# FFN stage: silu by one tanh, separate gate and up signals, identity products in the third norm, GpSimd's low parts behind x_n

### What is the reference?

```python
def dequantize(imatrix, scales, zeros, group_size, out_dtype):   # group_size = 128
    rs = jnp.repeat(scales, group_size, axis=0)
    rz = jnp.repeat(zeros, group_size, axis=0)
    return ((imatrix.astype(rs.dtype) - rz.astype(rs.dtype)) * rs).astype(out_dtype)
# x is (128, 512) here; gate_w and up_w are (512, 1792), down_w is (1792, 512)
gate = jax.nn.silu(jnp.dot(x, dequantize(gate_w, ...)))
up = jnp.dot(x, dequantize(up_w, ...))
return jnp.dot(gate * up, dequantize(down_w, ...))
# in the caller:
x = x + ffn(_layernorm(x), ...)
```

### What was edited?

The sigmoid of three ScalarE passes becomes one tanh pass, and the constants go into VectorE's two products; ScalarE loads the table for it ahead of time. Gate and up of a group are signalled each by its own semaphore. TensorE runs twelve 128x128 products of the identity before its third transposes. GpSimd waits for both halves of the third `x_n`, scales the two up pieces, and then makes all twelve low parts of the down weight, where before six of those came first.

```diff
--- before.py
+++ after.py
@@ -36,7 +36,6 @@
 ZC = 448
 
 SPLIT = (IT - 1) // GI * GI
-EARLY = 6
 LATE = 7
 DT_B_C = ((0, R), (R, R + N), (R + N, R + 2 * N))
 SCALE = float(HD) ** -0.5
@@ -192,7 +191,7 @@
             "deq_int deq_cast deq_sub deq_pool deq_dve nT_filled nT_act nT_dve u_filled g_filled conv_a conv_ok sil_a u_ok gsil_a gs_ok "
             "ssm_filled rms_ok spn_ok bc_split tr_filled dt_ok dt_one diag_ok delta_filled neg_ok nabs_ok dl_a delta_ok du_ok "
             "bb_filled bb_act bb_dve zero_ok dA_ok dBu_dve dBu_pool scan_ok yc_ok yc_pool y_filled y2_ok y2_used x2_ok "
-            "gu_filled fs_a wdn_high wdn_low h_part h_high h_low down_filled fin_ok act_seq dve_seq"
+            "gate_filled up_filled fs_a wdn_high wdn_low h_part h_high h_low down_filled fin_ok act_seq dve_seq"
         ).split()
         q = {n: sem(n) for n in names}
         aux_filled = [q["aux_filled0"], q["aux_filled1"]]
@@ -440,14 +439,13 @@
                 pool.tensor_tensor(w_dnL[:, i, :], w_dn[:, i, :], w_dnH[:, i, :].bitcast(F32),
                                    ALU.subtract).then_inc(q["wdn_low"], 1)
 
-            for i in range(EARLY):
-                down_low(i)
+            pool.wait_ge(q["xn_ok"], 6)
             for u in range(by_pool, len(units)):
                 if not scaled_by_dve(u):
                     pool.wait_ge(q["deq_sub"], u + 1 - by_pool)
                     w = piece(*units[u])
                     pool.tensor_tensor(w, w, scales_at(u)[:, 0:ZC], ALU.mult).then_inc(q["deq_pool"], 1)
-            for i in range(EARLY, SPLIT):
+            for i in range(SPLIT):
                 down_low(i)
 
 
@@ -641,15 +639,16 @@
 
             act.wait_ge(q["stat_ok"], 3)
             rstd(stats[:, 7:8], norm[:, 0:1], eps[:, 0:1]).then_inc(q["rstd_ok"], 1)
+            act.preload_act_table_set("exp_and_others")
             take_nT(2)
             for i in range(dequantised, SPLIT):
                 down_high(i)
             for m in range(ffn_groups()):
                 n = min(GI, IT - GI * m) * T
-                act.wait_ge(q["gu_filled"], m + 1)
+                act.wait_ge(q["gate_filled"], m + 1)
                 if m >= 2:
                     act.wait_ge(q["h_part"], m - 1)
-                sigmoid(f_sig[m % 2][:, 0:n], banks[2 * (m % 2)][:, 0:n]).then_inc(q["fs_a"], 1)
+                act.activation(f_sig[m % 2][:, 0:n], banks[2 * (m % 2)][:, 0:n], ACT.Tanh, scale=0.5).then_inc(q["fs_a"], 1)
                 if GI * m < SPLIT:
 
                     act.wait_ge(q["h_part"], m + 1)
@@ -931,9 +930,11 @@
                 n = min(GI, IT - GI * m) * T
                 dve.wait_ge(q["fs_a"], m + 1)
                 hs = h_T[:, GI * m:GI * m + n // T, :].rearrange("p i t -> p (i t)")
-                chain(dve.tensor_tensor(f_sig[m % 2][:, 0:n], banks[2 * (m % 2)][:, 0:n], f_sig[m % 2][:, 0:n], ALU.mult))
-                dve.tensor_tensor(hs, banks[2 * (m % 2) + 1][:, 0:n], f_sig[m % 2][:, 0:n],
-                                  ALU.mult).then_inc(q["h_part"], 1)
+                chain(dve.scalar_tensor_tensor(f_sig[m % 2][:, 0:n], f_sig[m % 2][:, 0:n], 1.0, banks[2 * (m % 2)][:, 0:n],
+                                               ALU.add, ALU.mult))
+                dve.wait_ge(q["up_filled"], m + 1)
+                dve.scalar_tensor_tensor(hs, f_sig[m % 2][:, 0:n], 0.5, banks[2 * (m % 2) + 1][:, 0:n],
+                                         ALU.mult, ALU.mult).then_inc(q["h_part"], 1)
                 if GI * m < SPLIT:
 
                     g = slice(GI * m, GI * m + GI)
@@ -951,6 +952,11 @@
                 pe.matmul(dst, wh, xh, start=start, stop=False)
                 pe.matmul(dst, wh, xl, start=False, stop=False)
                 return pe.matmul(dst, wl, xh, start=False, stop=stop)
+
+            def hold_clock(n):
+
+                for _ in range(n):
+                    pe.matmul(banks[0][:, 0:P], ident[:], ident[:], start=True, stop=True)
 
             def start_aux(item):
                 pair, k = aux_of(item)
@@ -1194,6 +1200,7 @@
                 if m == ffn_groups() - 1:
                     mm.then_inc(q["down_filled"], 1)
 
+            hold_clock(12)
             transposes(2)
             for m in range(ffn_groups()):
                 if m >= 2:
@@ -1209,7 +1216,7 @@
                             last = pe.matmul(banks[2 * (m % 2) + side][:, c * T:(c + 1) * T],
                                              w[:, k4, i * P:(i + 1) * P], x_T[:, k4, :],
                                              start=(k4 == 0), stop=(k4 == KD - 1))
-                last.then_inc(q["gu_filled"], 1)
+                    last.then_inc(q[kind + "_filled"], 1)
                 if m >= 2:
                     down(m - 2)
             for m in range(ffn_groups() - 2, ffn_groups()):
```

### What did one profiled run look like?

How to read it: one execution, slowest core, us unless ns; L and a number is a source line. 1 busy time by engine, 2 the same in 40 slices (tenths; PEclk the granted TensorE clock), 3 DMA queues, 4 the chain that set the end, 5 groups by cost and what they waited for, 6 DMA issues and landing times.

```text
span 386.2 us, 5603 instructions
## 1 busy us (share of the span) xinstructions
PE 341.6 (88%) x2029; PEld 293.8 (76%) x2029; DVE 262.2 (68%) x391; ACT 194.3 (50%) x463; POOL 227.4 (59%) x175
## 2 busy tenths in 40 slices
PE   3999999999899999999999995999374787959996
PEld 2898999999778776777767653999364676839994
DVE  3738545646798677777744633649999999777721
ACT  4343535353466754765585631657643757422430
POOL 0665377785000028997899294999597577478100
PEclk9999999999999999999999996895556999978999
DMA  7643412000560079578758999479321000006000
GB/s 258 217 116 116 139 56 64 5 0 2 136 246 0 1 236 309 146 210 291 272 161 231 402 282 357 152 232 292 135 94 57 0 3 0 2 0 197 22 2 27
DMA packets 24909, 52.79 MB, mean 137 GB/s; under 512 B 2961, under 2 KB 17425, under 8 KB 24242
## 3 DMA queue, kind: packets, MB, share of 16 engines
q1 hardware_dynamic: 24160, 49.94, 40.7%
q10 hardware_dynamic: 722, 2.49, 1.7%
HBM read 52.16 MB, written 0.26 MB: 136 GB/s over the span
## 4 chain that ended last, share of the span: by engine, by line
PE 69%; DVE 16%; issue 7%; POOL 3%; DMA 2%; ACT 1%; SPq 0%; DVEq 0%; PEldq 0%; POOLq 0%; ACTq 0%
PE bank L951 15%; PE bank L953 15%; PE bank L952 15%; DVE dBu L889 6%; PE bank L1004 4%; PE bank L982 4%; PE bank L1209 3%; PE bank L1107 2%; PE bank L971 2%; PE bank L1115 2%; PE bank L1175 1%; DVE dBu L895 1%; PE bank L1031 1%; DVE dBu L864 1%; POOL dBu L429 1%
## 5 line engine op out<-in xcount | busy, mean ns | idle before, releaser
L530 ACT ACTIVATE PH<-bank 128x512 fp32r<-128x512 f32 x68 | 40.7, 598 | 44.5 <-PE bank L953 44.4
L803 DVE TENSOR_TENSOR PL<-bank,PH 128x512 fp32r<-128x512 f32 x68 | 46.4, 688 | 23.0 <-ACT bank L531 21.0
L413 POOL TENSOR_TENSOR w_gate<-w_gate,z_b 128x448 int32<-128x448 int32 x16 | 18.5, 1154 | 65.4 <-DMA s_b<-in_gate_s 65.4
L1175 PE MATMUL bank<-dBu,ident 128*128 128x128 f32 x256 | 35.2, 302 | 17.8 <-DVE dBu L895 17.7
L1175 PEld LDWEIGHTS bank<-dBu,ident 128*128 128x128 f32 x256 | 33.6, 214 | 19.3 <-DVE dBu L895 18.9
L732 DVE TENSOR_REDUCE part_max<-bank 128x2 f32<-128x512 f32 (+1 forms) x72 | 44.1, 656 | 4.8 <-PE bank L982 4.6
L625 ACT ACTIVATE bank<-delta,a_par 128x127 f32<-128x127 f32 x112 | 33.1, 352 | 19.2 <-DVE dBu L889 19.2
L531 ACT ACTIVATE bank<-bank 128x512 f32<-128x512 f32 x68 | 40.4, 594 | 0.0
L394 POOL TENSOR_SCALAR HH<-c_raw 128x1024 fp32r<-128x1024 f32 x7 | 19.4, 2771 | 24.3 <-PE bank L953 21.8
L429 POOL TENSOR_TENSOR dBu<-B_b,du 128x2048 f32<-128x2048 f32 x6 | 27.1, 4522 | 11.2 <-DVE dBu L895 11.2
L889 DVE TENSOR_TENSOR_SCAN dBu<-bank,dBu 128x1024 f32<-128x1024 f32 x14 | 31.3, 2268 | 0.0
(11 more groups left out here) (169 smaller groups left out, 896.1 us busy)
## 6 DMA issues: line engine op xcount, KB each, us to landing
c_raw<-in_ctx SPq DMA_DIRECT2D x8, 512.0 KB, 5.0
w_gate<-in_gate_w SPq DMA_DIRECT2D x4, 896.0 KB, 8.0
z_b<-in_gate_z SPq DMA_DIRECT2D x16, 224.0 KB, 5.2
s_b<-in_gate_s SPq DMA_DIRECT2D x16, 224.0 KB, 6.3
w_up<-in_up_w SPq DMA_DIRECT2D x4, 896.0 KB, 9.2
z_b<-in_up_z SPq DMA_DIRECT2D x16, 224.0 KB, 3.6
s_b<-in_up_s SPq DMA_DIRECT2D x16, 224.0 KB, 4.6
z_b<-in_down_z SPq DMA_DIRECT2D x14, 256.0 KB, 3.1
```

What stands on the lines that cost most here:

```text
L530: act.activation(PH[s % NP][:], scores[s % 3][:, :], ACT.Exp, scale=SCALE)
L803: dve.tensor_tensor(PL[s % NP][:], scores[s % 3][:, :], PH[s % NP][:].bitcast(F32), ALU.subtract).then_inc(q["pl_ok"], 1)
L1175: last = pe.matmul(banks[6 + i % 2][:, 0:T], ident[:], dBu[i % 3][:, m, :], start=False, stop=(m == N - 1))
```

### How long did it take before?

| what | us |
|---|---|
| median of three runs | 388.06 |
| lowest and highest run | 388.02, 388.41 |
| the profiled execution, own time | 388.08 |
| its span in the trace | 386.2 |
| TensorE busy in the span | 341.6 (88%) |
| VectorE busy in the span | 262.2 (68%) |
| GpSimd busy in the span | 227.4 (59%) |
| ScalarE busy in the span | 194.3 (50%) |

### Faster or slower?

Change in run time: +0.99%.

The changed kernel takes 391.73 us, the median of four runs (390.65 to 393.47), against 388.04 us for the kernel before (four runs, 386.92 to 388.41). The ratio is 1.0099, with a 95% interval of 1.0075 to 1.0123: it is slower by about 1%, and the forecast of 392.3 us is 0.6 us off. The ratios with their intervals are estimated from all runs of both kernels, so they can differ by 0.2% from the quotient of the two medians. Of all executions told of here one, of the kernel with the low parts last, was in a slower state of the chip (490.26 us, granted clock 0.646); it counts in that kernel's median of 384.7 us and not in its ratio.

A forecast was written before the change was run, and what follows sets the result against it. VectorE's chain to h_T of group 0, beside TensorE's, was taken to set group 2's start, with TensorE dense afterwards. 388.1 + 2.5 (later start) + 1.7 (lost clock) = 392.3 us, range 387.4 to 394.0.

The forecast's parts named there:

- 2.5 us (group 2 starts later): Start of group 2 of gate and up: 3.8 us more on VectorE less 1.35 us, so about 2.5 us later, near 364.5.
- VectorE and not TensorE sets the start of group 2: Before group 2: TensorE would be ready near 358 us, VectorE near 364.5, leaving TensorE idle for some 6 us.
- identity products, meant to keep the clock up: TensorE's third norm: if they keep the clock up, the first 32 gate products take 3.74 instead of 6.09 us.
- `x_n` gets shorter by 1.35 us: Third norm: the two halves no longer run beside GpSimd, 0.82 instead of 2.17 us, so everything behind starts 1.35 us earlier.
- the eight products would take 13.1 us instead of 9.3: VectorE behind the DMA wait: all eight run beside GpSimd's low parts, about 1.64 us each, 3.8 us more in all.
- GpSimd ran out of low parts: VectorE's eight products before the change: four ran beside a GpSimd product and four alone, 9.3 us in all.
- the pause costs clock: TensorE in group 2: after some 6 us idle, much of an earlier 2.35 us loss returns, counted as 1.7 us.
- the tanh does not help: Before group 2: the single tanh pass gains nothing, since VectorE is not waiting for ScalarE there.

### Why was the prediction right?

The main cause of the loss: the change moved GpSimd's subtractions that make the low parts of the down weight. Six of the twelve used to come first, during the third norm; now all twelve stand behind GpSimd's scaling of two pieces of the up weight. There they run all the while beside eight VectorE products that dequantise the down weight and read two SBUF tiles each, and stretch these from 9.4 to 12.3 us in sum. The product `h_T`, which releases TensorE's group 2 of gate and up, stands behind the eight. With six low parts put back ahead, and all the rest of the change kept, the kernel took 388.45 us, 1.0016 of before. With all twelve held back until the eight products were done, these took 0.69 us each, and the kernel took 384.7 us, 0.9885 of before.

The forecast was the sum 388.1 + 2.5 us (group 2 starts later) + 1.7 us (TensorE's clock falls in the pause ahead of it) = 392.3 us. Point by point:

- That VectorE and not TensorE sets the start of group 2: right. TensorE was ready 3.9 us earlier than before, at 357.7 us, and group 2 started 1.2 us later. The identity products, meant to keep the clock up, act on the chain that had nothing to gain; the shorter `x_n` acts on both chains.
- That `x_n` gets shorter by 1.35 us once GpSimd does not run beside it: right, 1.43 us. It brings VectorE to its eight products 1.95 us earlier instead of the 1.35 that were forecast: GpSimd's first up piece started 1.52 us earlier, and the time from there to the first of the eight, which waits for scales brought by DMA, was 0.43 us shorter.
- That the eight products would take 13.1 us instead of 9.3, eight times 1.64 us: right in kind, but too much. From the start of the first to `h_T`'s first step it was 12.4 us, with one short wait, against 9.3 before. The first took 0.77 us in place of 1.64, as it began when a low part was nearly over. With 22 more identity products on TensorE, in an execution where it began just behind the start of a low part, the eight took 13.6 us. The shorter stretch and the earlier start together made group 2 start 1.2 us later than before, where the forecast had 2.5.
- That before, GpSimd ran out of low parts, so that four of the eight ran alone: half right. Only the last two ran after its last low part, which ended at 358.8 us. The other two started at 354.57 and 355.28 us, while GpSimd waited 1.29 us, to 355.39, for ScalarE's high part of a tile. The sum of 9.3 us is not touched by it, but the pairing of the two engines rested on that wait as well as on the number of low parts.
- That the pause costs clock: right, but sized too small, at 1.7 us. After 5.55 us of idleness the granted clock was 0.50, and the time from the start of group 2 to the last add grew by 2.57 us. With 22 identity products in the pause the clock stayed at 1.00 and this stretch was 20.98 us, as before (21.04).
- That the tanh does not help: right. Before, ScalarE's three passes had ended 2.15 us before VectorE took up their result, at 360.6 us; now the one pass had ended 5.5 us before, with VectorE taking it up at 361.8 us.

So the mechanism held, and both terms of the sum were mis-sized: 2.5 and 1.7 us measured 1.2 and 2.6. The errors, 1.3 us too much and 0.9 us too little, went opposite ways. That 392.3 came within 0.6 us of 391.73 is partly luck.

The Trainium skill, page "SBUF — State Buffer", section "Who interferes with whom", says that a VectorE instruction with two SBUF inputs contends with a GpSimd instruction that reads SBUF, and one with at most one SBUF input, outside the two-port modes, does not. The traces agree with both halves: 1.5 to 1.8 us beside GpSimd for seven of the eight products with two SBUF inputs, against 0.69 us alone, and 0.69 us for `h_T`, which reads one PSUM bank and one SBUF tile, while GpSimd was busy. The two halves of `x_n`, which read one SBUF tile with a mean and a factor for each row, were slowed all the same, 2.17 against 0.74 us; whether they ran in a two-port mode no run shows.

### What carries over to other kernels?

Before reordering an engine off the critical path, ask what will run beside it at the new place: six low parts taken out of the norm made `x_n` 1.4 us shorter, and cost more where they met eight VectorE products on the chain to TensorE. Held back until these were done, the low parts held up nothing that TensorE waited for, and the kernel was 1.1% faster than before. Where two chains end within half a microsecond of each other, shortening the one that is not last gains nothing. On TensorE it can also lose: in the profiles, the identity products made the pause 1.6 us longer and the stretch to the last add 0.9 us longer, though the measured times do not confirm that loss (1.0102 of before without them, 1.0099 with them). Read the wait in front of the joint first, and change the chain that it names. Once VectorE's chain was short, with the low parts last, TensorE was ready at 358.0 us and `h_T` at 358.3: there a slower TensorE should show, so the identity products may pay in that kernel. It was not run without them.

### What did the runs show of the hardware that had not been expected?

- Beside a steady row of GpSimd products, VectorE's take turns with them: each of the eight ended 0.54 to 0.55 us after a GpSimd product had ended. A start at 349.39 us, shortly before a low part ended, or at 349.79 us in another kernel, just behind the start of one, made the same instruction 0.77 or 1.69 us long.
- The loss was mutual but uneven. Twelve low parts took 19.27 us beside the eight VectorE products, and 16.25 us when they came after them, when three `h_L` products of VectorE (two SBUF inputs too, 0.91 to 1.20 us instead of 0.69) still met them: 19% more, while the eight went from 5.5 to 12.3 us. In the changed kernel low parts started 1.23 us apart with VectorE idle (348.34, 349.57), and 1.68 us apart in step with its products (351.25, 352.93, 354.61).
- A pause of 2.71 us in front of group 2 left the granted clock at 1.00; behind pauses of 3.99, 4.15 and 5.55 us at the same place the next 32 gate products took 5.47, 5.43 and 6.46 us, against 3.84; the granted clock fell to 0.50 in the pause or, with the one of 3.99 us, 0.3 us behind it. The Trainium skill, page "TensorE: Matmul & The Clock Gate", section "What's actually happening", tells of the same two levels and ties them to how busy TensorE has been; the traces agree, with 0.50 behind each of these three pauses and 1.00 where identity products filled the pause. Yet in the third norm of the kernels without the identity products, where TensorE came back after 2.81 us, with four transposes and a further 0.57 and 0.56 us of waiting before the gate products, these took 5.23 and 5.36 us: the length of the last pause alone does not tell.
